# mLSTM attention with a mixture of experts: shorter routing per batch entry, and unused products on TensorE between the gate chain and the first expert

**Profiler page.** The page is one execution under the profiler, slowest core; times in us unless marked ns, Lnnn a source line. Parts: engine busy times, 40 slices in busy tenths (PEclk is TensorE's granted clock), DMA queues, the critical chain, the costliest instruction groups (busy, mean ns, idle before and its releaser), DMA issues.

```text
span 372.2 us, 6391 instructions
## 1 busy us (share of the span) xinstructions
PE 302.1 (81%) x2161; PEld 255.8 (69%) x2161; DVE 237.4 (64%) x633; ACT 195.6 (53%) x373; POOL 202.8 (54%) x272
## 2 busy tenths in 40 slices
PE   0696589898978762308999999999999999999970
PEld 0564357676666641306999998999989999998960
DVE  6751757999888998403665676765667656675320
ACT  1346556674676530303666665666656566665500
POOL 3460621337655574652833584855948559485670
PEclk9999569999999996555999999999999999999995
DMA  6940292002202212726535543455534542000110
GB/s 194 352 157 2 72 341 69 30 30 86 87 30 69 76 66 80 232 71 236 169 87 178 163 150 123 141 168 170 154 123 143 157 160 75 21 23 14 50 56 14
DMA packets 34248, 43.00 MB, mean 116 GB/s; under 512 B 4354, under 2 KB 27600, under 8 KB 34088
## 3 DMA queue, kind: packets, MB, share of 16 engines
q1 hardware_dynamic: 28648, 32.84, 27.9%
q0 software_dynamic: 4608, 9.53, 7.5%
q10 hardware_dynamic: 960, 0.23, 0.4%
HBM read 30.71 MB, written 14.81 MB: 122 GB/s over the span
## 4 chain that ended last, share of the span: by engine, by line
PE 60%; DVE 15%; issue 6%; POOL 6%; DMA 5%; ACT 3%; SPq 1%; POOLq 0%; DVEq 0%; ACTq 0%
PE ps_s L1116 25%; PE ps_a L1133 11%; PE ps_f L1133 5%; PE ps_o L1133 5%; DMA x_all<-in_x_dram 3%; POOL slots L420 3%; DVE cmat L831 3%; PE ps_x L1095 2%; PE ps_a L1147 2%; DVE x_all L811 1%; PE ps_f L944 1%; PE ps_o L1020 1%; PE ps_s L956 1%; DVE stat L795 1%; ACT row L574 1%
## 5 line engine op out<-in xcount | busy, mean ns | idle before, releaser
L888 DVE TENSOR_TENSOR w_lo<-w_raw,w_hi 128x512 fp32r<-128x512 f32 x56 | 44.7, 798 | 57.3 <-ACT w_hi L622 57.2
L616 ACT ACTIVATE g_f<-ps_s,b_cols 128x512 f32<-128x512 f32 x64 | 44.1, 688 | 63.5 <-PE ps_s L1116 63.2
L895 DVE TENSOR_TENSOR g_lo<-g_f,g_hi 128x512 fp32r<-128x512 f32 x64 | 50.8, 794 | 5.1 <-ACT g_hi L626 5.1
L1116 PE MATMUL ps_s<-x_hi,w_hi 128*128 128x512 f32 x128 | 52.1, 407 | 0.7 <-DVE x_lo L852 0.7
L481 POOL DMA_INDIRECT out_dram<-res,token x32 | 33.7, 1052 | 33.2 <-DVE res L879 26.4
L1116 PE MATMUL ps_s<-x_hi,w_lo 128*128 128x512 f32 x128 | 51.3, 401 | 0.0
L1116 PE MATMUL ps_s<-x_lo,w_hi 128*128 128x512 f32 x128 | 51.3, 400 | 0.0
L471 POOL DMA_INDIRECT acc<-out_dram,token x32 | 34.0, 1063 | 27.3 <-DMA out_dram<-res,token 19.0
L420 POOL DMA_INDIRECT slots<-row,slot_i x32 | 32.5, 1017 | 29.8 <-DVE row L738 22.9
L626 ACT ACTIVATE g_hi<-g_f 128x512 fp32r<-128x512 f32 x64 | 39.8, 622 | 0.3
L622 ACT ACTIVATE w_hi<-w_raw 128x512 fp32r<-128x512 f32 x56 | 34.8, 622 | 0.0
(11 more groups left out here) (214 smaller groups left out, 741.0 us busy)
## 6 DMA issues: line engine op xcount, KB each, us to landing
w_raw<-in_L_ffn_W_dram SPq DMA_DIRECT2D x64, 256.0 KB, 2.9
slots<-pad_row SPq DMA_DIRECT2D x1, 4160.0 KB, 15.6
xg<-slots SPq DMA_DIRECT2D x7, 520.0 KB, 3.9
x_all<-in_x_dram SPq DMA_DIRECT2D x4, 512.0 KB, 9.4
c_all<-in_ctx_dram SPq DMA_DIRECT2D x4, 512.0 KB, 9.9
out_dram<-x_all SPq DMA_DIRECT2D x8, 256.0 KB, 2.2
b_b<-in_L_ffn_b_dram SPq DMA_DIRECT2D x1, 1024.0 KB, 6.4
xg<-slots SPq DMA_DIRECT2D x4, 130.0 KB, 2.2
```

Of the source, the lines that this page charges most:

```text
L616: nc.scalar.activation(g_f[:, g % 3, :], ps_s[:, (g % 2) * CAP:(g % 2 + 1) * CAP], ACT.Gelu, bias=b1_cols[:, g:g + 1]).then_inc(gelu_done, 1)
L888: nc.vector.tensor_tensor(w_lo[(e + 1) % 2][:, j, :], w_raw[:, j, :], w_hi[(e + 1) % 2][:, j, :].bitcast(F32), ALU.subtract).then_inc(w_lo ...
L895: nc.vector.tensor_tensor(g_lo[:, g % HJ, :], g_f[:, g % 3, :], g_hi[:, g % HJ, :].bitcast(F32), ALU.subtract).then_inc(g_lo_ready, 1)
L1116: last = mm(bank, a, b[:, s, k, :], start=(n == 0), stop=(n == 3 * KC - 1))
```

**Timings so far.**

| | value |
|---|---|
| median of 3 runs | 375.26 us |
| profiled execution, its own time | 373.96 us |
| its span | 372.2 us |
| PE (TensorE) busy | 302.1 us (81%) |
| DVE (VectorE) busy | 237.4 us (64%) |
| POOL (GpSimd) busy | 202.8 us (54%) |
| ACT (ScalarE) busy | 195.6 us (53%) |
| mean granted TensorE clock | 0.919 |

**Computes.**

```python
x = x + mlstm(layernorm(x), ctx, ctx, ...)     # 8 batch entries x 256 tokens x 256, 8 heads
x = x + ffn(layernorm(x), ...)

def ffn(x, Wr, br, W1, b1, W2, b2):            # E = 8 experts, K = 2 per token, hidden 1024
    logits = xf @ Wr + br                      # xf: 2048 tokens x 256
    topv, topi = top_k(logits, 2)
    gates = softmax(topv)
    rank = cumsum(sel) - sel                   # place of a token in its expert's list
    keep = (sel > 0) & (rank < cap)            # cap = 512 tokens per expert
    xg = tokens gathered by (expert, rank)
    h = gelu(xg @ W1[e] + b1[e]); out = h @ W2[e] + b2[e]
    final[token] += out * gate
```

**Change tried.** Routing is moved and shortened. The ranks product, the slot numbers and the indirect writes of a batch entry move from lag 6 to lag 5, router logits from lag 5 to lag 4, and the loop has 20 steps instead of 21. The router's bias is added by a product of one row on TensorE. A slot is now `rank * 8 + expert`, and the ranks product delivers that number directly: its ones and triangle hold 8, and an added product brings the expert's number. Ranks at or over the capacity fall out of the bounds by themselves. VectorE no longer computes the gate values. ScalarE writes one exponential per token to the row, and the gate is made from it once per expert. The token number is written by GpSimd. In the last batch entry VectorE computes one half of the normalised row and ScalarE the other. The loads of an expert's rows from `slots` have a stride of eight rows.

`keep_clock(n, bank)` issues `n` products of 128x128 by 128x512 in bf16 into a PSUM bank, and nothing reads their result. It is called at 5 places of the gate chain (24 products), once per unit ahead of the attention product, at places of the last four steps, and 40 products plus 4 around the transposes of the first expert's rows.

```diff
@@ setup of the routing constants @@
-    TOKEN, FIRST, GATE = D, D + 1, D + 2
+    TOKEN, FIRST, GATE = D, D + 1, D + 3
-            nc.gpsimd.memset(stri[:, :], 1.0)
+            nc.gpsimd.memset(stri[:, :], float(E))
-            nc.gpsimd.memset(ones_b[:, :], 1.0)
+            nc.gpsimd.memset(ones_b[:, :], float(E))
+            nc.gpsimd.tensor_scalar(iota_b[:, :], iota_e[:, :], 1.0 / (E * P), 0.0, ALU.mult, ALU.add)
-                rows = slots[e * CAP:(e + 1) * CAP, :].rearrange("(t p) r -> p t r", p=P)
+                rows = slots.rearrange("(t p e) r -> e p t r", p=P, e=E)[e]
@@ GpSimd @@
             def scatter(b, halves):
+                pool.wait_ge(token_set, b + 1)
+                pool.wait_ge(gexp_ready, b + 1)
                 pool.wait_ge(placed, b + 1)
...
-                    link(nc.gpsimd.tensor_tensor(rs_1[:, :], rs_1[:, :], eps_half[:, 0:2], ALU.pow))
-                    for i in range(2):
+                    nc.gpsimd.tensor_tensor(rs_1[:, :], rs_1[:, :], eps_half[:, 0:2], ALU.pow).then_inc(rs_1_ready, 1)
+                    pool.wait_ge(rs_1_ready, b + 1)
+                    for i in range(1 if b == NBATCH - 1 else 0, 2):
                         last = nc.gpsimd.tensor_scalar(nb_1[:, i:i + 1], mv_1[:, i, 0:1], rs_1[:, i:i + 1], -1.0, ALU.mult, ALU.mult)
                     last.then_inc(x1_rstd, 1)
-                if step == UNITS + 1:
-                    scatter(5, [1])
-                if (b := batch_at(step, 6)) is not None:
-                    scatter(b, [0])
+                if (b := batch_at(step, 5)) is not None:
+                    scatter(b, [0] if step == UNITS - 1 else range(2))
+                if (b := batch_at(step, 4)) is not None:
+                    pool.wait_ge(row_ready, b + 1)
+                    nc.gpsimd.iota(row[:, b % ROWS, :, TOKEN].bitcast(U32), pattern=[[P, 2]], base=2 * b * P,
+                                   channel_multiplier=1).then_inc(token_set, 1)
                 if (b := batch_at(step, 2)) is not None:
                     pool.wait_ge(h_stats, b + 1)
                     link(nc.gpsimd.tensor_scalar(rs_h[:, :], mv_h[:, :, 1], LN_EPS, None, ALU.add))
                     nc.gpsimd.tensor_tensor(rs_h[:, :], rs_h[:, :], eps_half[:, 0:2], ALU.pow).then_inc(h_rstd, 1)
-                if (b := batch_at(step, 6)) is not None and b != 5:
-                    scatter(b, [1])
+                if step == UNITS:
+                    scatter(5, [1])
             pool.wait_ge(w_phase, 1)
@@ ScalarE @@
             def pair_exp(b):
-                act.wait_ge(picked, b + 1)
-                nc.scalar.activation(gexp[:, b % 2, :], gdiff[:, b % 2, :], ACT.Exp).then_inc(gexp_ready, 1)
+                act.wait_ge(topped, b + 1)
+                for i in range(2):
+                    last = nc.scalar.activation(row[:, b % ROWS, i, GATE:GATE + 1], top[:, i, 0:1], ACT.Exp,
+                                                bias=top[:, i, 1:2], scale=-1.0)
+                last.then_inc(gexp_ready, 1)
...
-                if (b := batch_at(step, 5)) is not None:
-                    act.wait_ge(row_turned, b + 1)
-                    if b >= 1:
-                        act.wait_ge(router_done, b)
-                    nc.scalar.activation(rowT[:, :, :], ps_r.rearrange("p (k s) -> p k s", k=KC), ACT.Copy).then_inc(rowT_ready, 1)
...
-                    for i in range(2):
+                    for i in range(1 if b == NBATCH - 1 else 0, 2):
...
-                if (b := batch_at(step, 6)) is not None and b <= 5:
-                    pair_exp(b)
                 if step + 1 < UNITS:
                     decay_exp(step + 1)
+                if (b := batch_at(step, 5)) is not None:
+                    pair_exp(b)
+                if (b := batch_at(step, 4)) is not None:
+                    act.wait_ge(row_turned, b + 1)
+                    if b >= 1:
+                        act.wait_ge(router_done, b)
+                    nc.scalar.activation(rowT[:, :, :], ps_r.rearrange("p (k s) -> p k s", k=KC), ACT.Copy).then_inc(rowT_ready, 1)
@@ VectorE @@
+            def routing(b):
+                dve.wait_ge(router_done, b + 1)
+                if b >= 1:
+                    dve.wait_ge(gexp_ready, b)
+                for i in range(2):
+                    last = nc.vector.max(top[:, i, :], ps_r[:, i * E:(i + 1) * E])
+                last.then_inc(topped, 1)
+                dve.wait_ge(topped, b + 1)
+                for i in range(2):
+                    last = nc.vector.max_index(topi[:, i, :], top[:, i, :], ps_r[:, i * E:(i + 1) * E])
+                link(last)
+                pair = row[:, b % ROWS, :, FIRST:FIRST + 2]
+                link(nc.vector.tensor_copy(pair, topi[:, :, 0:2]))
+                nc.vector.tensor_tensor(hot[:, :, :, :], iota_e[:, :].unsqueeze(1).unsqueeze(1).broadcast_to([P, 2, 2, E]),
+                                        pair.unsqueeze(3).broadcast_to([P, 2, 2, E]), ALU.is_equal).then_inc(picked, 1)
+                dve.wait_ge(picked, b + 1)
+                link(nc.vector.tensor_reduce(chosen[:, :], hot[:, :, :, :].rearrange("p i k e -> p e (i k)"), AX_X, ALU.add))
+                nc.vector.tensor_tensor(before[:, b + 1, :], before[:, b, :], chosen[:, :], ALU.add).then_inc(counted, 1)
+            def last_row_half():
+                b = NBATCH - 1
+                dve.wait_ge(rs_1_ready, b + 1)
+                dve.wait_ge(rows_out[(b - ROWS) % 2], 64 * ((b - ROWS) // 2 + 1))
+                nc.vector.tensor_scalar(row[:, b % ROWS, 0, 0:D], x_all[:, 2 * b, :], mv_1[:, 0, 0:1], rs_1[:, 0:1],
+                                        ALU.subtract, ALU.mult).then_inc(half_ready, 1)
             def slots_of(b):
                 dve.wait_ge(ranked, b + 1)
-                nc.vector.tensor_tensor(hotrank[:, :, :, :], hot[:, b % 2, :, :, :],
+                nc.vector.tensor_tensor(hotslot[:, :, :, :], hot[:, :, :, :],
                                         ps_r[:, 64:64 + 2 * E].rearrange("p (i e) -> p i e", i=2).unsqueeze(2)
                                         .broadcast_to([P, 2, 2, E]), ALU.mult).then_inc(hot_ranked, 1)
                 dve.wait_ge(hot_ranked, b + 1)
...
                 if b >= 2:
                     dve.wait_ge(rows_out[b % 2], 64 * (b // 2))
...
+                with nc.allow_low_precision(reason="sums of whole numbers below 2**24 into uint32, exact"):
+                    nc.vector.tensor_reduce(slot_i[:, b % 2, :].rearrange("p (i k) -> p i k", i=2), hotslot[:, :, :, :], AX_X,
+                                            ALU.add).then_inc(placed, 1)
...
-                if (b := batch_at(step, 6)) is not None:
-                    slots_of(b)
                 if (b := batch_at(step, 2)) is not None:
                     heads_joined(b)
+                if (b := batch_at(step, 5)) is not None:
+                    routing(b)
                 if (b := batch_at(step, 3)) is not None:
                     x1_of(b)
                 if (b := batch_at(step, 5)) is not None:
-                    routing(b)
+                    slots_of(b)
+                if step == UNITS + 1:
+                    last_row_half()
...
+                link(nc.vector.tensor_scalar(gate_2[:, s, :], xg[:, s, :, GATE], 1.0, None, ALU.add))
                 nc.vector.scalar_tensor_tensor(out=gate_w[:, s, :], in0=xg[:, s, :, FIRST], scalar=float(e),
-                                               in1=xg[:, s, :, GATE], op0=ALU.is_equal, op1=ALU.mult)
-                link(nc.vector.scalar_tensor_tensor(out=gate_2[:, s, :], in0=xg[:, s, :, FIRST], scalar=float(e),
-                                                    in1=xg[:, s, :, GATE + 1], op0=ALU.not_equal, op1=ALU.mult))
-                nc.vector.tensor_tensor(gate_w[:, s, :], gate_w[:, s, :], gate_2[:, s, :], ALU.add).then_inc(weights_ready, 1)
+                                               in1=xg[:, s, :, GATE], op0=ALU.is_equal, op1=ALU.max)
+                link(nc.vector.reciprocal(gate_2[:, s, :], gate_2[:, s, :]))
+                nc.vector.tensor_tensor(gate_w[:, s, :], gate_w[:, s, :], gate_2[:, s, :], ALU.mult).then_inc(weights_ready, 1)
@@ TensorE @@
+            def keep_clock(n, bank):
+                for _ in range(n):
+                    mm(bank, identb[:, :], mask[:, :], start=True, stop=True, skip_group_check=True)
...
+            pe.wait_ge(consts, 2)
+            keep_clock(6, ps_s[:, 0:512])
...
-            pe.wait_ge(consts, 2)
...
                skip_group_check=True).then_inc(csum_done, 1)
+            keep_clock(3, ps_s[:, 0:512])
...
             last.then_inc(a_turned, 1)
+            keep_clock(6, ps_s[:, 0:512])
...
+            keep_clock(5, ps_a[:, 512:1024])
...
                     pe.wait_ge(exps_in, 1)
+                    keep_clock(4, ps_a[:, 0:512])
...
             def attend(u):
+                if u >= 1:
+                    pe.wait_ge(oT_copied, u)
+                keep_clock(1, ps_o[:, :])
                 pe.wait_ge(c_ready, u + 1)
```

(103 more changed lines are left out.)

**After the run.** New time over old: 1.074, so slower.

The changed kernel takes 402.47 us (median of 4 runs, 400.79 to 404.35) against 374.7 us before (median of 4 runs, 373.89 to 375.37), a ratio of 1.074 with a 95% interval from 1.069 to 1.080. It is slower by 28 us. The span of the profiled execution goes from 372.2 to 400.2 us.

A forecast was written before the change was run, and what follows sets the result against it. It took VectorE (8.88 of 10 us), with TensorE close, to bound the loop, and chains of short operations at half clock to bound routing to first expert. Gains of 7.7, 4, 2.5 and 3 us, together 17, less one, gave 359 us (352 to 368).

The forecast's parts named there:

- Loop: Attention loop: VectorE sheds 2.2 us per entry, TensorE then limits; 1.1 us gained for each of seven entries, 7.7 us.
- eleven operations: Attention loop, VectorE per batch entry: logits, differences, a sum, capacity test, slot steps, gates and copies go, 0.17 us each.
- the slower side: Loop: ranks product waiting on top-2, with unused products, stalls odd steps over 2.5 us beyond routing's gain; 380 us, slower 0.06.
- had taken off 1 us: Whole sum: one us subtracted from 17 us for unused products that stand in front of real ones.
- End of routing: Last entry's routing: fewer small operations 1.1 us, router product 0.9, halved row operation and earlier slots about 2; sum 4 us.
- The shorter routing: End of routing: six or seven small operations fewer, 1.1 us; halved row operation and earlier slots, about 2 us.
- First expert products: First expert: 18 products took 6.73 us at half clock, need 4.2 us; 2.5 us saved.
- Gate chain: Gate chain to the first units, at clock 0.50: TensorE's share on the chain halves, about 3 us saved.

**Why the prediction was wrong.**

**The main cause of the loss is the order of TensorE's list in the loop.** The change put the ranks product ahead of the next unit's decay product, where it waits for VectorE's top-2, and the router product into the same step as the transposes it depends on, where it waits for ScalarE's copy. With these two products alone moved behind ready work, and all else of the change kept, the kernel takes 373.56 us instead of 402.47 us (ratio to before 0.998 instead of 1.074). Moving only the ranks product gave 395.35 us, only the router product 388.93 us (one execution). In the profiled executions the loop, from the first to the last scores times decay (`cmat`), shrinks by 12.5 and 15.4 us, and by 26.7 us with both. How the loss divides between the two is uncertain, as the profile with the ranks product moved is of the fastest of four executions that lie 8 us apart.

**How two waits of 2.4 us and less cost 5.2 us for each pair of steps.** TensorE works its list off in order, and VectorE's next operation needs scores that stand at the end of that list. So the cost is the wait itself, the ready work behind it that no longer runs in the shadow of VectorE (one attention product started at 118.60 us with its operand ready at 113.64 us), and half clock on a part of that work. The Trainium skill says in "TensorE: Matmul & The Clock Gate", section "Step-by-step: what each phase is for", that only weight loads are pulled ahead and that matmuls stay in program order; the trace agrees, no product overtook the ranks product in its 2.38 us of waiting.

The largest part of the cost is the clock. The windows from the fifth to the last `cmat` (length; busy of PE, PEld, DVE, ACT, POOL; PEclk, DMA share, GB/s), first the kernel before, then the changed kernel, then the one with both products moved:

```profile
68.55:133.81 65.26, 56.56 (x562) 43.55 (x560) 59.85 (x229) 41.69 (x97) 35.96 (x57) 1.00 0.17 58
```

```profile
65.94:164.00 98.06, 82.17 (x619) 61.24 (x617) 53.85 (x173) 42.44 (x101) 39.88 (x65) 0.77 0.12 41
```

```profile
67.85:137.05 69.20, 67.82 (x614) 51.67 (x612) 54.10 (x173) 42.74 (x101) 39.46 (x65) 0.90 0.17 57
```

The changed kernel is 32.8 us longer here: TensorE is idle for 7.2 us more and busy for 25.6 us more. A mean clock of 0.77 means about 45 us at half clock, and if TensorE was busy in all of them, full clock would have made them 22 us shorter; that is an estimate from the row, and an upper one. It leaves 3 us for added work. With both products moved the same reckoning gives 7.3 us less idle time than before, 4 us more work and 7 us by the clock. So the order cost the smaller part by idle time, and the larger part went with a clock that fell more often: 0.77, against 0.90 with both products moved. That the clock recovers with the order is measured; that it falls because of the waits is not shown, as with both products moved it also fell, and there TensorE waited for only 0.4 us in all from 71 to 137 us.

**Loop, forecast 7.7 us faster, measured 31.5 us slower.** The step that failed: from VectorE's savings and TensorE's idle share I counted a gain of 1.1 us for each of seven entries, as if TensorE's 1.35 idle us of 10 could be filled, and as if its clock stayed full. A busy share says nothing about order. The savings on VectorE were real: it is busy for 9.7 us per pair of steps with both products moved and was for 10.9 us before, a saving of 1.2 us where the forecast had 1.9 us for eleven operations. There the pairs of steps at full clock take 11.2 us against 12.0, a gain close to the 1.1 us of the forecast. Falls of the clock, in four steps at 1.6 to 2.2 us each, took more than that away. I also named the mechanism that began the loss, the ranks product waiting for the top-2 ahead of the next decay, and gave the slower side 0.06 and 380 us. It deserved far more: the ranks product can't start before that step's `cmat` and top-2 are through, while the decay product ahead of which it was put is ready before them. What I missed beside it was the router product's round trip through ScalarE, and the clock in the loop.

**The longer router product was left out of the sum.** It went from 0.96 us (eight products, full clock) to about 1.8 us, because the bias comes in by products of one row:

```profile
99.05 0.38 PE L1064 MATMUL ps_x<-br_b,ones 1*128 1x8 f32 x2
99.36 0.61 PE L1066 MATMUL ps_x<-wr_sb,rowT 128*128 128x8 f32 x4
99.90 0.38 PE L1064 MATMUL ps_x<-br_b,ones 1*128 1x8 f32 x2
99.99 1.22 DVE L824 TENSOR_TENSOR cmat<-ps_s,decay 128x1024 f32<-128x1024 f32 x1
100.22 0.61 PE L1066 MATMUL ps_x<-wr_sb,rowT 128*128 128x8 f32 x4
```

(99.05 to 100.83 us; the timeline of the kernel with both products moved.) That is 0.8 us per entry to spare VectorE one addition of 0.14 us. Of the unused products the forecast had taken off 1 us. Without the 16 of them that stand one per unit, in the good order, the time was 369.9 us instead of 373.56, with intervals that touch.

**End of routing, forecast 4 us faster, measured 0.2.** The last unit's attention product stood behind the last wait in the loop as well, and started 3.3 us after its `cmat` had ended. With the two products moved the stretch from the last `cmat` to the first expert product takes 34.5 us against 36.9 before, 2.4 us of the 4. The shorter routing, to which the forecast gave 3.1 of the 4 us, did not bring this by itself: with both products moved and no unused product anywhere the stretch takes 38.3 us, and 34.1 us with the unused products outside the units. In this order the gain is theirs.

**First expert products, forecast 2.5 us faster: measured 2.3.** The 18 products take 4.42 us against 6.73, and the stretch from the first of them to the end is 2.0 us shorter.

**Gate chain, forecast 3 us faster, measured 1.3.** Full clock came, 1.00 instead of 0.50 from 40 to 46 us. The term was too large because most of the chain there is operations of other engines and a transfer: from 38 us to the first `cmat` TensorE has 2.64 us of the chain before and 1.59 us after. The gain is also small beside its spread: in the kernels of the experiments that keep this part as changed, the first `cmat` comes between 47.60 and 48.85 us, against 49.15 us before.

**The unused products taken by place.** With the order repaired, those outside the units are worth 6.0 us (375.93 us with none, 369.9 us with all but the per-unit ones). The Trainium skill says in "TensorE: Matmul & The Clock Gate", section "What's actually happening", that "the default state is throttled, and activity releases the throttle". The traces agree for the gate chain, where the same work ran at 0.50 without the unused products and at 1.00 with them. In the loop activity alone did not hold the clock: with both products moved it fell at 113 us, after TensorE had been busy for 13.63 of 14 us.

**What to carry to other kernels.**

Before a product moves to an earlier place in TensorE's list, ask of each wait it carries whether the result is already there when the list arrives, and what ready work stands behind it; idle share answers neither. A small product that depends on a fresh result of another engine belongs behind the products which the fullest engine needs next, one step later if there is room. Products that keep the clock up paid here where TensorE would stand idle on a chain at half clock, and did not keep it up where TensorE was the fullest engine. Before TensorE's time in a loop is taken from rows at full clock, ask what the loop costs if the clock falls: here that was the larger part of the loss. And relieving VectorE by one-row products on TensorE is only worth it when TensorE has the time.

**What the runs showed of the hardware that was not expected.**

The clock fell to its lower level (1.2 of 2.4 GHz) in stretches where TensorE had hardly been idle. With both products moved the windows read (columns as above):

```profile
99.00:113.00 14.00, 13.63 (x134) 10.62 (x132) 12.26 (x40) 8.17 (x20) 8.74 (x15) 1.00 0.19 67
...
113.00:115.00 2.00, 2.00 (x20) 1.71 (x19) 1.83 (x9) 1.32 (x4) 0.48 (x1) 0.66 0.00 0
115.00:117.00 2.00, 2.00 (x15) 1.37 (x15) 1.26 (x6) 0.34 (x2) 0.79 (x2) 0.50 0.39 131
```

In the kernel with both products moved and no per-unit product, the windows of single microseconds read:

```profile
99.00:100.00 1.00, 1.00 (x12) 0.96 (x12) 0.82 (x3) 0.18 (x1) 0.83 (x3) 1.00 0.38 137
100.00:101.00 1.00, 0.84 (x10) 0.70 (x8) 0.88 (x7) 0.15 (x1) 0.73 (x2) 1.00 0.00 0
101.00:102.00 1.00, 1.00 (x16) 0.97 (x15) 0.95 (x4) 1.00 (x3) 0.00 (x0) 0.66 0.00 0
102.00:103.00 1.00, 1.00 (x9) 0.76 (x10) 0.96 (x3) 0.51 (x3) 0.00 (x0) 0.50 0.00 0
103.00:104.00 1.00, 1.00 (x12) 1.00 (x11) 0.51 (x5) 0.00 (x0) 0.54 (x2) 0.50 0.77 262
```

What TensorE did before it fell at 101 us was the router product (97.9 to 99.7 us), the decay product and the turn back of the heads. In the next pair of steps the same list ran at 1.00 throughout (111.3 to 116.7 us, a step of 5.38 us). The kernel before waited up to 1.35 us in the loop for VectorE and kept 1.00 from 60 to 140 us, and with only the ranks product moved TensorE was idle for 1.4 us of a step of 8.2 us and kept 1.00 from 86.4 to 108.4 us. So a wait of TensorE did not always come before a fall, nor a fall after every wait. What makes the clock fall in one pair of steps and not in the next was not tried and stays open; it is the remaining question of the 0.90 in the loop with the good order.
